# Batch 0's feed-forward entry moved into the last two heads, batch 1's norms in halves, head 0's queries on SyncE's queue

### Which function is being tuned?

```python
x = x + layernorm(attn(layernorm(x)))     # hyperbolic attention
x = x + layernorm(ffn(layernorm(x)))      # channel mix

def attn(x):                              # h = 16 heads of dh = 16
    v = log_map(mu, x)
    q, k = proj_h(v @ Wq.T), proj_h(v @ Wk.T)   # clip dims 1.. to +-5, dim 0 = sqrt(1 + sum of squares + EPS)
    vv = heads(v @ Wv.T)
    sc = (-q0 * k0 + q[1:] . k[1:]) / dh ** 0.5
    out = softmax(sc) @ vv
    return project(exp_map(mu, out @ Wo.T))     # norm, sinh, clip to +-8, dim 0 from the rest

def ffn(x):
    x_prev = x shifted by one token (zero ahead of each batch's first)
    xr, xk = mu_r * x + (1 - mu_r) * x_prev, mu_k * x + (1 - mu_k) * x_prev
    return sigmoid(xr @ W_r.T) * (relu(xk @ W_k.T) ** 2 @ W_v.T)
```

### Which lines change?

- Turns of chunks 0 to 3 are issued within heads 30 and 31; VectorE mixes these chunks straight from PSUM.
- Batch 1's exp map and norms run for chunks 4 and 5 first, then for 6 and 7. Chains of small operations are generators: `run` waits after each operation, `beside` takes steps of two chains in turn. The norm's product with a scale and the residual become one operation (`fold`); the shift goes into `less` and `bias`. Roots are by VectorE's integer guess and three steps in place of ScalarE's square root.
- ScalarE writes tokens of chunks 4 to 7 and the last normalisation of every chunk; GpSimd has the small chains of the last norm for chunks 0 to 5; VectorE adds the last residual.
- Reciprocals of some heads are cut in eighths between the maxima; batch 0's served steps are spread over other heads.
- SyncE issues the last load of head 0's queries, ahead of the last keys, and head 1's load goes behind chunk 4's stores. ScalarE and VectorE take the third log map inside the last early chunk.

```diff
-FIRST_TURN = 12
+TURNS = {(HEADS - 2, 12): 0, (HEADS - 1, 2): 1, (HEADS - 1, 7): 2, (HEADS - 1, 12): 3}
...
 sync:
             store0(BC - 1)
+            load_last_queries()
             load_first(BC - 1)
-            load_head(0, 1, 1)
             for t in range(4):
                 store(BC, t)
+            sp.wait_ge(s_k[0], loads_of(0, LOADS_K))
+            sp.wait_ge(s_q[0], loads_of(0, LOADS_Q))
+            load_head(0, 1, 1)
             store0(BC)
...
 gpsimd: residual(c) and the last residual are gone;
+            out_scale(0, BC)      # 21 linked operations: mean, variance, root of 3 steps, scale and bias
+            out_scale(BC, 2)
...
 scalar:
+            def scaled_rows(dst, src, c, done):
+                for j in range(CB):
+                    blk = c * CB + j
+                    last = nc.scalar.activation(dst(j), src[:, blk, :], ACT.Identity, scale=sc["rstd"][:, blk:blk + 1],
+                                                bias=sc["bias"][:, blk:blk + 1])
+                last.then_inc(done, 1)
+            def to_tokens(c):
+                act.wait_ge(e_rstd, c - BC + 1)
+                act.wait_ge(f_tr, c - 1)
+                scaled_rows(lambda j: token[:, c % 2, j, :], x_sb, c, f_token)
+            def finish(c):
+                if c < OWN_RSTD:
+                    act.wait_ge(f_scale_pool, c // BC + 1)
+                else:
+                    act.wait_ge(f_scale, c - OWN_RSTD + 1)
+                scaled_rows(lambda j: y_sb[:, c * CB + j, :], y_sb, c, f_norm)
...
 vector:
+            def beside(*chains):
+                running = [(chain, None) for chain in chains]
+                while running:
+                    going = []
+                    for chain, at in running:
+                        if at:
+                            dve.wait_ge(*at)
+                        at = next(chain, False)
+                        if at is not False:
+                            going.append((chain, at))
+                    running = going
...
+            def fold(c):
+                for j in range(CB):
+                    blk = c * CB + j
+                    last = nc.vector.scalar_tensor_tensor(x_sb[:, blk, :], v_sb[:, blk, :], sc["scale"][:, blk:blk + 1],
+                                                          x_sb[:, blk, :], ALU.mult, ALU.add)
+                    if j + 1 < CB:
+                        yield None
+                last.then_inc(e_x1, 1)
+                yield e_x1, c + 1
+                yield from layer_stats_steps(x_sb, e_bn1, c)
...
+            def front(c):
+                dve.wait_ge(f_tr, c + 1)
+                after(dve, f_mix, 2 * c)
+                for w in (1, 0):
+                    for k in range(KT):
+                        nc.vector.tensor_scalar(previous_of(c)[:, w, k, 1:CT], ps[:, 4 + k, 0:CT - 1],
+                                                omu_sb[:, w, k:k + 1], None, ALU.mult)
+                link(first_column(c))
+                if c + 1 < BC:
+                    link(nc.vector.tensor_copy(edge[:, c % 2, :], ps[:, 4:6, CT - 1:CT].rearrange("p k o -> p (k o)")))
+                for w in (1, 0):
+                    mix_way(c, w)
...
-            for g in (HEADS - 2, HEADS - 1):
-                copy_out(g)
-                invert(g)
+            copy_out(HEADS - 2)
+            invert(HEADS - 2)
+            front(1)
+            to_tokens(3)
+            front(2)
+            front(3)
+            copy_out(HEADS - 1)
+            invert(HEADS - 1)
...
             for n in range(QC):
                 share(HEADS // KH - 1, n)
+            out_stats(4)
+            out_stats(5)
+            run(exp_map(2, HALF_B))
+            run(clip_rows(4, 2))
+            beside(out_norm(2, HALF_B), exp_map(3, HALF_B, summed=True))
+            gate_values(0)
+            run(fold(4))
+            beside(token_scale(4), fold(5))
+            gate_values(1)
+            beside(token_scale(5), clip_rows(6, 2))
+            gate_values(2)
             mix(4)
+            gate_values(3)
+            run(out_norm(3, HALF_B))
             mix(5)
+            run(fold(6))
+            gate_values(4)
+            beside(token_scale(6), fold(7))
+            beside(token_scale(7), gated_stats(0, BC))
             mix(6)
+            gate_values(5)
+            run(gated_stats(4, 2))
+            add_out(0)
+            add_out(1)
             mix(7)
+            gate_values(6)
+            run(gated_stats(6))
+            add_out(2)
+            run(out_scale(6))
+            add_out(3)
+            gate_values(7)
+            run(gated_stats(7))
+            run(out_scale(7))
+            add_out(4)
...
+            add_out(7)
...
 tensor:
             product_k(0)
+            product_r(0)
+            pe.wait_ge(s_oT, HEADS)
             for c in range(BC, CHUNKS):
                 out_product(c, 6)
+            product_k(1)
+            product_r(1)
             pe.wait_ge(e_woc, 2 * CHUNKS)
+            product_kv(0)
+            product_k(2)
+            product_kv(1)
...
+            product_kv(2)
+            turn_tokens(4)
+            product_r(3)
+            product_kv(3)
+            product_k(4)
...
+            product_kv(7)
```

More of the change, by code:

```diff
@@ L101, in sandwich @@
         probs = work[:, 0:PROBS * T].rearrange("p (n q) -> p n q", n=PROBS)
[L102 to L105, removed]
+        by_way = "p (b w k t) -> p b w k t"
+        y_flat, v_flat = (t[:, :, :].rearrange("p a b -> p (a b)") for t in (y_sb, v_sb))
+        mixed_work = work[:, T + 16:3 * T + 16].rearrange(by_way, b=2, w=2, k=KT)
+        mixed_y = y_flat[:, 0:4 * KT * CT].rearrange(by_way, b=2, w=2, k=KT)
+        mix_prev = v_flat[:, 0:4 * KT * CT].rearrange(by_way, b=2, w=2, k=KT)
         token = sb("token", [P, 2, CB, D])
@@ L128, in sandwich @@
             parts[:, :, :, :].rearrange("p t s n -> p (t s n)").bitcast(F32))]
+        mixed = [vT, mixed_y[:, 0], mix_prev[:, 1], mixed_y[:, 1]] + [mixed_work[:, c % 2] for c in range(BC)]
+        squared = [square[:, 2:4, :], shares[3][:, 0:KT, :]]
         late_parts0 = sb("late_parts0", [P, PARTS, CH], F16)
@@ L296, in load_first, with load_last_queries @@
                     sp.dma_start(kT[0][row + 3 * DH:row + SHIFT_ROW, cols], low[0:DH - 1, :]).then_inc(s_k[0], 16)
+            def load_last_queries():
+                c = BC - 1
+                for t in range(2):
+                    sp.wait_ge(s_store[t], 16 * (c + 1))
+                sp.wait_ge(s_store0[c % 2], 64 * (c // 2 + 1))
+                row = c // 2 * HALF
+                queries = q_parts[0, :, :, 0, c * CT:(c + 1) * CT].rearrange("s i t -> (s i) t")
+                sp.dma_start(qT[0][row:row + HALF, c % 2 * CT:(c % 2 + 1) * CT],
+                             queries.unsqueeze(0).broadcast_to([2, 2 * DH, CT])).then_inc(s_q[0], 16)
             for c in range(BC):
@@ L689, in _ @@
             act.wait_ge(s_pv, HEADS * KB)
-            to_xT(0)
-            relu_squares(0)
-            out(BC)
+            relu(0)
+            squares(0)
             gate(0)
[L694 to L720, removed]
@@ L721, in _ @@
-            token_norm(CHUNKS - 1, CB)
+            for c in range(BC, CHUNKS):
+                out(c)
+            for c in (1, 2):
+                relu(c)
+                squares(c)
+                gate(c)
+            relu(3)
+            squares(3)
+            to_tokens(4)
+            previous(4)
+            gate(3)
+            to_tokens(5)
+            relu(4)
+            squares(4)
+            previous(5)
+            gate(4)
+            relu(5)
+            squares(5)
+            gate(5)
@@ L724, in _ @@
+            to_tokens(6)
+            previous(6)
+            to_tokens(7)
+            relu(6)
+            squares(6)
+            previous(7)
+            gate(6)
+            finish(0)
+            finish(1)
+            relu(7)
+            squares(7)
+            finish(2)
+            finish(3)
+            gate(7)
+            finish(4)
+            finish(5)
+            finish(6)
+            finish(7)
         @block.vector
@@ L732, in link, with mark, run @@
                 dve.wait_ge(s_link, links[0])
+            def mark(ins):
+                links[0] += 1
+                ins.then_inc(s_link, 1)
+                return s_link, links[0]
+            def run(chain):
+                for at in chain:
+                    if at:
[5 more added lines that the diff above has]
+                    for chain, at in running:
+                        if at:
+                            dve.wait_ge(*at)
+                        at = next(chain, False)
+                        if at is not False:
+                            going.append((chain, at))
+                    running = going
             def small(name, b, n=KB):
@@ L742, in layer_stats, with layer_stats_steps @@
                 last.then_inc(done, 1)
+            def layer_stats_steps(src, done, c, first=0):
+                for j in range(CB):
```

(97 more changed lines are left out.)

367 lines of the change are left out of this document (144 added, 223 removed).

### What did one profiled run look like?

How to read it: one execution, slowest core, us unless ns; L and a number is a source line. 1 busy time by engine, 2 the same in 40 slices (tenths; PEclk the granted TensorE clock), 3 DMA queues, 4 the chain that set the end, 5 groups by cost and what they waited for, 6 DMA issues and landing times. The chain is left out here.

```text
span 1306.0 us, 20368 instructions
## 1 busy us (share of the span) xinstructions
PE 1174.0 (90%) x7696; PEld 354.5 (27%) x7696; DVE 770.5 (59%) x1268; ACT 1120.9 (86%) x1346; POOL 107.7 (8%) x113
## 2 busy tenths in 40 slices
PE   3784899999999999999999999999999999986894
PEld 1441222222222222222222222222212222154563
DVE  6675455466445654574445555576676566137987
ACT  3574899999999999999999999999989999965572
POOL 0232010001000100000000000000003000000113
PEclk9897899999999999999999999999999999988998
DMA  6222011111111111111111111111111110000003
GB/s 190 64 75 70 25 38 40 41 41 43 40 41 41 43 40 41 41 35 35 37 42 35 39 31 31 32 38 39 38 34 33 33 33 10 13 9 0 1 25 105
DMA packets 41053, 53.46 MB, mean 41 GB/s; under 512 B 9409, under 2 KB 28985, under 8 KB 40955
## 3 DMA queue, kind: packets, MB, share of 16 engines
q1 hardware_dynamic: 40659, 51.89, 14.1%
q10 hardware_dynamic: 296, 0.27, 0.1%
HBM read 31.00 MB, written 12.58 MB: 33 GB/s over the span
## 5 line engine op out<-in xcount | busy, mean ns | idle before, releaser
L629 ACT ACTIVATE work<-ps 128x1024 f32<-128x1024 f32 x1024 | 970.2, 1022 | 60.9 <-PE ps L1483 59.3
L1496 PE MATMUL ps<-work,v_head 128*32 128x512 f32 x4096 | 547.3, 606 | 0.4 <-ACT work L629 0.4
L917 DVE TENSOR_REDUCE group_max<-ps 128x2 f32<-128x1024 f32 x256 | 313.2, 1226 | 194.6 <-PE ps L1358 194.6
L1483 PE MATMUL ps<-q_three,k_three 64*128 64x512 f16 x2048 | 397.1, 388 | 31.9 <-ACT work L629 21.3
L1483 PEld LDWEIGHTS ps<-q_three,k_three 64*128 64x128 f16 x2048 | 98.1, 92 | 627.8 <-ACT work L629 532.8
L1358 PE MATMUL ps<-group_sums,q_three 48*128 48x512 f16 x512 | 99.8, 387 | 18.5 <-DMA q_three<-q_parts 10.3
L1496 PEld LDWEIGHTS ps<-work,v_head 128*32 128x32 f32 x4096 | 80.7, 108 | 120.2 <-issue 110.2
L1151 DVE RECIPROCAL inverse<-oT 128x512 f32<-128x512 f32 x32 | 107.1, 3347 | 0.1
L1145 DVE COPY oT<-ps 128x512 f32<-128x512 f32 x32 | 22.0, 689 | 79.6 <-PE ps L1496 79.5
L415 POOL TENSOR_TENSOR v_head<-v_sb,one_col 128x256 f32<-128x256 f32 x32 | 19.6, 615 | 546.9 <-PE ps L1496 546.9
L924 DVE TENSOR_SCALAR shift_row<-ps 16x128 f16<-16x128 f32 x32 | 8.9, 279 | 81.2 <-PE ps L1365 81.2
(11 more groups left out here) (176 smaller groups left out, 780.3 us busy)
## 6 DMA issues: line engine op xcount, KB each, us to landing
k_three<-k_parts SPq DMA_DIRECT2D x62, 128.0 KB
q_three<-q_parts SPq DMA_DIRECT2D x62, 128.0 KB
x_sb<-in_x SPq DMA_DIRECT2D x8, 512.0 KB, 7.4
y_sb<-oT SPq DMA_DIRECT2D x128, 32.0 KB, 2.5
out<-y_sb SPq DMA_DIRECT2D x8, 512.0 KB, 2.9
k_three<-k_parts SPq DMA_DIRECT2D x62, 64.0 KB
q_parts<-parts SPq DMA_DIRECT2D x16, 240.0 KB, 3.3
k_parts<-parts SPq DMA_DIRECT2D x16, 240.0 KB, 4.6
```

The lines of the kernel that those rows point to most:

```text
L629: nc.scalar.activation(probs[:, (g * KB + kb) % PROBS, :].rearrange("p (f a q) -> p f a q", f=2, a=2)[:, :, half, :], ps[:, half * 2:half ...
L917: nc.vector.tensor_reduce(group_max[:, g % 2, :, pair], ps[:, bank:bank + 2, :], AX_X, ALU.max).then_inc(s_gmax, 1)
L1483: last = nc.tensor.matmul(ps[:, half * 2 + n, :], kT[g % 3][rows, kb * P:(kb + 1) * P], qT[g % 3][rows, half * CT:(half + 1) * CT], start= ...
L1496: last = nc.tensor.matmul(ps[c * VW:(c + 1) * VW, 6 + g % 2, :], v_head[:, g % 2, kb, :], probs[:, (g * KB + kb) % PROBS, c * CT:(c + 1) * ...
```

### How long did it take before?

| | before |
|---|---|
| median of 3 runs | 1307.86 us |
| profiled execution: time, span | 1308.08 us, 1306.0 us |
| TensorE busy | 1174.0 us (90%) |
| ScalarE busy | 1120.9 us (86%), of it exponentials 970.2 us in 1024 instructions |
| VectorE busy | 770.5 us (59%) |
| GpSimd busy | 107.7 us (8%) |
| feed-forward products, 8 chunks | k 36.3 us, r 28.9 us, kv 29.0 us |
| first and last exponential | 133.59 us, 1148.91 us |

### Faster or slower?

Run time went down by 1.4%.

The changed kernel takes 1288.24 us (median of 4 runs, 1287.76 to 1290.56) against 1307.73 us before: ratio 0.9864, 95% interval 0.9847 to 0.988. It is 19.5 us faster, inside the forecast range and 8 us above the forecast time. The profiled execution took 1287.98 us with a span of 1286.2 us.

The account below looks back on a forecast made before the run. Heads were taken as bound by ScalarE's exponentials and TensorE together, the change acting mainly on the 157 us behind them. 1307.9 - 22 + 2 - 4 - 3 gave about 1281, set to 1280 us, range 1267 to 1293.

Parts of the forecast that it names:

- Most of TensorE's waits behind the heads come from batch 1's norm chain, while TensorE has too little of batch 0 to do: Behind the heads: TensorE works 114.6 of 157 us; some 43 us are waits, most from batch 1's chain starting at 1184.58.
- The mix of chunk 4, the first of batch 1, 63 us behind the heads' end: Behind the heads: chain starts near 1170 instead of 1184.58, so chunk 4's mix comes at about 1212, some 28 us earlier.
- The mix of chunk 7, the last, 110 us behind the heads' end, and the last add's end at 132 us: Behind the heads: mix 7 near 1259, last add's end near 1281 instead of 1302.6, taking off 22 us.
- Adds that wait for ScalarE's last normalisation make VectorE lag: After chunk 4's mix: VectorE's fixed order has adds waiting for ScalarE's finishes, so it lags again; no separate size given.
- Three more turns cost 2 us in the heads, the spread norm work saves 3: Inside the heads: three more turns cost about 2 us; splitting batch 0's norm work over the heads saves about 3 us.
- Head 0's queries come 4 us sooner: Ahead of head 0: its queries, whose landing ended a 10.30 us wait at 119.78, come some 4 us sooner.
- The way to the other side: Products: 100 us of them at the lower clock, GpSimd's chains holding finishes, then about 1315 us; slower had chance 0.03.
- the 0.95 given to faster: Whole kernel: chance 0.95 that the change makes it faster, against 0.02 for same and 0.03 for slower.

### Why was the prediction right, and where its sum was off?

The forecast was 1280 us (1267 to 1293), of it 22 us off the part behind the heads, 1 us off the heads and 4 us off the start; 1288.24 us was measured.

Some terms first. A chunk is 512 tokens, chunks 0 to 3 batch 0 and 4 to 7 batch 1. In the feed-forward part a chunk is turned (transposed by TensorE) and mixed (blended by VectorE with its previous tokens); TensorE's products k, r and kv follow, then VectorE's gate, the last layer norm and the add of the residual. Places behind the heads are counted from the end of the last exponential.

The main cause, as measured: 12.1 of the 19.5 us come from the part behind the heads, where VectorE and TensorE reach batch 1's feed-forward part sooner. The mix of chunk 4 starts 64.5 us behind the heads where it took 91.3 us. Two edits bring most of that lead, and neither alone brings much of it to the end: with the turns and mixes of chunks 1 to 3 put back behind the heads that mix comes at 77.9 us and the kernel takes 1300.27 us instead of 1288.24, and with batch 1's norms in one chain instead of two halves it comes at 73.9 us and the kernel takes 1298.42 us. In all three kernels about 14 us of the lead are lost again between that mix and the end: 26.8, 13.3 and 17.3 us of lead over the kernel before became 12.1, -0.9 and 3.6 us. Another 6.8 us come from an earlier first exponential, and 0.9 us from the heads.

- **Most of TensorE's waits behind the heads come from batch 1's norm chain, while TensorE has too little of batch 0 to do.** Right. With the early entry TensorE was busy 29.8 of the first 32 us; with the entry put back it waited 12.69 us in one piece for the first gate, and the whole part behind the heads took 158.0 us, no less than before the change (157.0 us).
- **The mix of chunk 4, the first of batch 1, 63 us behind the heads' end.** Right: 64.5 us. The durations of the kernel before, put together in the new order, gave it within 2 us, in part because two errors went against each other: the chain started 1.8 us sooner than forecast, and from there to the mix it took 3.3 us more.
- **The mix of chunk 7, the last, 110 us behind the heads' end, and the last add's end at 132 us.** This is the term that was mis-sized: 113.8 and 140.4 us. Of the 8.4 us, 1.5 arose ahead of mix 4, 2.3 from there to mix 7 and 4.6 behind it. The last gate started 2.3 us behind its product, since VectorE's order had adds ahead of it that wait for ScalarE (5.24 us for the add of chunk 2); the last k product took 5.40 us instead of 3.6; the last four adds came in one block of 4.62 us behind the last scale. From the last add to the end of the span it was 4.6 us, before 3.4. A gain of 22 us was forecast behind the heads; 12.1 us came.
- **Adds that wait for ScalarE's last normalisation make VectorE lag.** This was in the forecast, and the runs put a price on it. With mix 7 issued ahead of two adds, of which the first waits 8.35 us for ScalarE, the kernel takes 1281.51 us. With chunk 6's norm, tokens and turn brought forward, so that mix 6 comes 14.7 us behind mix 5 instead of 18.5, it takes 1283.48 us. So 6.7 us and about 5 us of the lead, each taken alone, are given back by the order of work. The turn and three products of one chunk need 11.2 us of TensorE (1209.23 to 1220.45 us), three chunks 33.7. From the k product of chunk 4 to that of chunk 7 it takes 47.2 us (before 34.1, with one kv product fewer in between): some 13 us there are waits and products that ran slowly behind them.
- **Three more turns cost 2 us in the heads, the spread norm work saves 3.** Right in sum (-0.9 for -1) and nearly in its parts. With the three turns, and the mixes behind them, taken out of the heads again, these took 1012.70 us; with the turns in them they took 1013.75 to 1014.67 us in six kernels, so the turns cost 1 to 2 us. Before the change they took 1015.32 us, which leaves a saving of some 2.6 us for the rest: a stall of 3.45 us ahead of 976 us is gone. That the spread steps removed the stall was read from the trace and not tried alone.
- **Head 0's queries come 4 us sooner.** The term was too small: the first exponential came 6.8 us sooner. SyncE's queue, which the change names, is one way to it and not the only one. With the load back on ScalarE's queue and all else changed the kernel takes 1288.51 us, the same, with the first exponential at 127.62 us instead of 126.75; with the third log map late but SyncE loading, it takes 1290.14 us, with the first exponential at 128.47 us. Four other kernels whose part ahead of the heads is that of the changed kernel had it at 126.12 to 127.88 us, so neither loss is clear of the spread. What held the load before was ScalarE's program order: the third log map, with its waits for VectorE, stood ahead of it, and it was issued at 111.41 us; the queries then took until 119.78 us. Leaving ScalarE's queue and moving the log map each undo the same wait. How much of the gain is due to head 1's keys and queries being loaded later, which no run undid, stays open.
- **The way to the other side**, the products at the lower clock and GpSimd's chains holding the finishes, came only in small. Three products behind waits took 6.50, 5.98 and 5.40 us instead of 3.6, some 7 us together. GpSimd's chain for chunks 0 to 3 took 6.5 us (1236.77 to 1243.32) and was done 6 us before ScalarE came to use it.

That the total was only 8 us off is partly luck: behind the heads 9.9 us of gain were missing, and the start gave 2.8 us more than its term. With a margin of 2%, the 0.95 given to faster was too sure: the forecast time lay 2.1% below the time before, the measured one 1.4%.

Not tried alone: the reciprocals in eighths, the roots moved from ScalarE to VectorE, the norm's product and the residual as one operation, and the last norm's work moved to other engines (its normalisation to ScalarE, the add to VectorE, its small chains to GpSimd). The roots' move and the order of work leave one table load of 1.28 us behind the heads where there were twelve. The Trainium skill, in "ScalarE: Activation LUTs", section "What ACT_TABLE_LOAD costs", gives about 1283 ns for the load and about 1380 ns for a drain with every switch to a different set. The trace agrees with the first number; at the switch looked at it shows no second stretch: before, a load at 1209.43 us follows the activation that ends at 1209.42, and the next activation starts at 1210.83.

### What carries over to other kernels?

When a second batch's norm is a chain that one engine works off, give TensorE the first batch's work ready mixed before the chain begins, and start the chain on the first half that is there; check afterwards how the lead travels, step by step (here 12.6, 18.5 and 18.1 us between mixes), since an engine's fixed order gives it back where a result that nobody waits for stands ahead of one that TensorE needs (here two adds ahead of the last mix, 6.7 us). A DMA that an engine issues from its own queue waits for what stands ahead of it in that engine's program: here it was issued at 111.41 us behind the log map, and at 106.75 us from the same queue with the log map moved. Look at the issue time before blaming the queue.

### What did the runs show of the hardware?

- Small VectorE operations that depend on each other followed each other every 0.20 us (1160.77, 1160.97, 1161.17); with two chains in turn one started every 0.08 to 0.12 us for most of the way (1173.64, 1173.75, 1173.84). A norm and an exp map of 8 columns side by side took 8.4 us (1172.76 to 1181.2); one after the other in the same kernel, the exp map, with four operations more, took 6.8 us (1160.40 to 1167.15) and the norm 7.5 us (1210.57 to 1218.05). Operations of 16 columns took 0.17 us (1185.00 before), as did those of 8 (1160.77 after): halving the batch made no operation shorter, it only let the chain start sooner.
- TensorE's granted clock was 1.00 (the 2.4 GHz level) in a stretch in which it worked without a wait from 1151.15 to 1178.98 us, and 0.55, so mostly the 1.2 GHz level, behind a wait of 3.60 us; the kv product there took 6.50 us. Behind waits of 1.50 us (1205.70) and 1.78 us (1151.15) the products kept their usual 3.7 us and 3.5 us apiece. The stretches of the changed kernel (columns of the first view; the clock is the third number from the end):

```profile
1151.00:1180.00 29.00, 27.82 (x112) 21.20 (x112) 22.53 (x138) 12.78 (x32) 0.00 (x0) 1.00 0.00 1
1182.00:1189.00 7.00, 6.43 (x17) 5.15 (x18) 6.93 (x28) 0.00 (x0) 0.00 (x0) 0.55 0.01 2
```
- The same pair of transfers of the shift row took 2.5 us from issue to the first scores before the change (130.36 to 132.88) and with the log map late (125.23 to 127.76). It took 4.2 us in the changed kernel, and 3.8 to 4.9 us in the four kernels that share its start. Other traffic is the likely reason, which was not tried alone: in 3 us around the issue the DMA engines moved 50 GB/s in the changed kernel, and 1 GB/s with the log map late (stretches of the one and of the other):

```profile
121.00:124.00 3.00, 0.38 (x1) 0.09 (x1) 1.42 (x5) 0.00 (x0) 0.00 (x0) 0.50 0.14 50
```

```profile
124.00:127.00 3.00, 0.38 (x1) 0.09 (x1) 1.81 (x5) 0.00 (x0) 0.00 (x0) 0.50 0.01 1
```

- GpSimd's linked operations of 16 columns followed each other every 0.30 us (after: 1239.22, 1239.52, 1239.83), VectorE's every 0.21 (before: 1185.62, 1185.83, 1186.04).
